# Three attention stages of a fused two-layer block: operand rows grouped by head, half-height scores and maxima in two banks, and a table for TensorE's order

**Trace summary.** The page is one execution under the profiler, slowest core; times in us unless marked ns, Lnnn a source line. Parts: engine busy times, 40 slices in busy tenths (PEclk is TensorE's granted clock), DMA queues, the critical chain, the costliest instruction groups (busy, mean ns, idle before and its releaser), DMA issues.

```text
span 152.3 us, 2981 instructions; the slowest of 8 cores (148.1 to 152.3 us)
## 1 busy us (share of the span) xinstructions
PE 137.8 (90%) x1134; PEld 82.7 (54%) x1134; DVE 79.0 (52%) x216; ACT 86.4 (57%) x202; POOL 44.5 (29%) x69
## 2 busy tenths in 40 slices
PE   7889999999999899789687989987889999899993
PEld 3669344544443344268444459833354554399993
DVE  4302798999974031539761457645968402351121
ACT  4442965596888982035896127202596784069820
POOL 8999959999970000100000010020000000100000
PEclk9999999999999999999999999999999999999988
DMA  5689920000034999840000000000000000000000
GB/s 118 146 205 283 305 76 4 0 4 0 4 103 92 157 283 313 311 161 0 4 0 0 4 0 0 4 0 0 2 0 4 2 0 4 0 0 4 0 0 17
DMA packets 7414, 9.95 MB, mean 65 GB/s; under 512 B 480, under 2 KB 4840, under 8 KB 7400
## 3 DMA queue, kind: packets, MB, share of 16 engines
q1 hardware_dynamic: 7400, 9.76, 23.1%
HBM read 9.30 MB, written 0.46 MB: 64 GB/s over the span
## 4 chain that ended last, share of the span: by engine, by line
PE 49%; issue 24%; DVE 10%; ACT 10%; DMA 3%; POOL 2%; SPq 1%; POOLq 0%; DVEq 0%; ACTq 0%
PE PS L1207 7%; PE PS L1216 7%; PE PS L990 5%; PE PS L1072 5%; ACT prob L514 5%; PE PS L1059 4%; PE PS L1035 4%; DMA pack_keys<-in_keys 3%; PE PS L927 3%; ACT Qop L500 2%; DVE mst L733 2%; PE PS L937 2%; PE PS L942 2%; POOL rs L343 2%; DVE Qop L716 1%
## 5 line engine op out<-in xcount | busy, mean ns | idle before, releaser
L514 ACT ACTIVATE prob<-PS 128x512 f32<-128x512 f32 x56 | 31.6, 597 | 7.2 <-PE PS L1059 6.3
L343 POOL TENSOR_TENSOR rs<-veps,minus_half 128x1 f32<-128x1 f32 (+1 forms) x5 | 2.9, 578 | 85.0 <-DVE veps L642 85.0
L927 PE MATMUL PS<-warm 128*128 128x512 bf16 x91 | 25.1, 400 | 0.9 <-POOL warm L363 0.9
L733 DVE TENSOR_REDUCE mst<-PS 128x2 bf16<-128x1024 f32 (+1 forms) x20 | 23.6, 1219 | 3.1 <-PE PS L1035 3.0
L1059 PE MATMUL PS<-Qop,Kop 128*128 128x128 bf16 (+1 forms) x160 | 20.0, 242 | 1.6 <-ACT prob L514 0.5
L1072 PE MATMUL PS<-prob,Vop 128*32 128x128 f32 (+1 forms) x320 | 20.0, 326 | 1.4 <-ACT osb L520 0.8
L1035 PE MATMUL PS<-Kop,Qop 128*128 128x512 bf16 (+1 forms) x64 | 17.1, 353 | 1.1 <-DVE Qop L716 0.6
L1059 PEld LDWEIGHTS PS<-Qop,Kop 128*128 128x128 bf16 x160 | 11.7, 98 | 11.6 <-ACT prob L514 5.1
L743 DVE RECIPROCAL rden<-PS 128x4 f32<-128x4 f32 (+1 forms) x12 | 2.3, 190 | 22.4 <-PE PS L1083 22.4
L927 PEld LDWEIGHTS PS<-warm 128*128 128x128 bf16 x91 | 9.2, 106 | 8.0 <-issue 2.2
L1216 PE MATMUL PS<-w2s,hid 128*128 128x128 f32 x96 | 13.3, 288 | 0.0
(11 more groups left out here) (175 smaller groups left out, 182.1 us busy)
## 6 DMA issues: line engine op xcount, KB each, us to landing
w1s<-in_w SPq DMA_DIRECT2D x1, 2064.0 KB, 12.2
w2s<-in_w SPq DMA_DIRECT2D x1, 2048.0 KB, 17.5
w1s<-in_w SPq DMA_DIRECT2D x1, 1032.0 KB, 10.0
w2s<-in_w SPq DMA_DIRECT2D x1, 1024.0 KB, 13.0
pack_middle_rows<-in_middle_rows SPq DMA_DIRECT2D x1, 520.0 KB, 9.2
pack_middle<-in_middle SPq DMA_DIRECT2D x1, 449.5 KB, 7.8
kept_k<-kparts SPq DMA_DIRECT2D x1, 384.0 KB, 3.4
Kop<-kept_k SPq DMA_DIRECT2D x2, 192.0 KB
```

Source lines behind the costliest of these rows:

```text
L514: S.activation(prob[:, u % 2, s * BANK:(s + 1) * BANK], PS[:, score_bank_of(a, u, s), :], ACT.Exp, scale=a.exp_scale).then_inc(a.exp_done, 1)
L733: V.tensor_reduce(mst[:, u, per * b:per * (b + 1)], PS[:, at:at + a.max_width, :].rearrange("p b (h k) -> p (b h) k", k=a.keys), AX.X, ALU ...
L927: mm(PS[:, bank, :], repeated(P), repeated(BANK), start=True, stop=True)
```

**Starting point.**

| what | value |
|---|---|
| time, median of 3 | 154.08 us |
| the profiled execution: its own time | 154.09 us |
| its span (slowest core; all cores 148.1 to 152.3) | 152.3 us |
| busy: TensorE, VectorE, ScalarE, GpSimd | 137.8, 79.0, 86.4, 44.5 us |
| granted TensorE clock of that core | 0.991; full until the last slices |
| cross0: first operand build to first turn of its result | 18.94 to 59.46 us |
| self: the same | 67.71 to 85.29 us |
| cross1: VectorE starts on its queries' norm, and the norm behind its projection | 100.19 and 131.94 us |
| experts 0, experts 1 (first matmul) | 89.92, 134.03 us |
| share of the chain that ended last: TensorE, issue, VectorE, ScalarE | 49%, 24%, 10%, 10% |
| GpSimd's last selection and last mask work | 9.4 and 44.7 us |

**Task.**

```python
# cross0
q = _ln(q, qn_w, qn_b) * scale          # q, k: (b, s, 16 heads, 8)
k = _ln(k, kn_w, kn_b)
attn = jnp.einsum('bihd,bjhd->bhij', q, k)
attn = jnp.where(padding_mask[:, None, None, :], attn, -jnp.inf)
p = jax.nn.softmax(attn, axis=-1)
ctx = jnp.einsum('bhij,bjhd->bihd', p, v).reshape(b, s1, c)
out = ctx @ Wo.T + bo
...
# experts of a layer
h = jax.nn.relu(jnp.einsum('nd,edf->enf', xf, W1) + b1[:, None, :])
y = jnp.einsum('enf,efd->end', h, W2) + b2[:, None, :]
out = jnp.einsum('ne,end->nd', w, y)
```

**Change tried.** Projection columns and the normalised operands are put head by head (four heads of 8 dimensions, a unit, are 32 adjacent rows). Reordering is done on the chip: VectorE copies `cmat` and `ident`, GpSimd copies the weights, and small matmuls reorder scales and biases. A selection matmul reads the 32 rows of one unit, and two or four units are interleaved, each into its own bank. `Qop` becomes a pair of heads like `Kop`; a scores or maxima matmul contracts over the 64 rows of one head, and the even and the odd head follow each other into two banks. The maxima are taken of two banks into a blank tile, turned into a whole PSUM tile and added to the query operand by VectorE, with no copy on ScalarE. The key mask is now a matmul for every key piece. ScalarE moves 11, 7 and 4 operand pieces of the three stages, VectorE 1, 1 and 0. Scores take three banks in turn. The value operand is 9 columns wide in place of 32, and GpSimd blanks no query operands. Tables set the order.

```diff
-VW = 32
+VW = DH + 1
-        Qop = [sb(f"Qop{i}", [P, H, a.nq], BF16) for i, a in enumerate(A)]
+        Qop = [sb(f"Qop{i}", [P, PAIRS, a.nq], BF16) for i, a in enumerate(A)]
+        ACT_MOVES = ((1, 2, 3, 4, 5, 7, 6, 9, 8, 11, 10), (0, 1, 3, 4, 6, 5, 7), (0, 2, 1, 3))
+        DVE_MOVES = ((0,), (2,), ())
+        TURNS_MADE = ((7, 8, 9, 10, 12, 13, 15, 16, 18, 19, 21, 22, 23, 23, 24, 24),
+                      (4, 7, 8, 8),
+                      (4, 5, 7, 9, 11, 12, 12, 12))
+        VALUES_MADE = ((0, 0, 0, 0, 1, 1, 2, 2, 3, 3, 4, 4, 5, 5, 6, 8), (0, 1, 2, 4), (0, 0, 0, 2, 3, 4, 5, 8))
+        EVACUATED = ((15, 22, 32, 32), (4, 6, 8, 8), (8, 11, 16, 16))
+        def score_place(s):
+            return (4, 5, 7)[s % 3]
...
-            def max_row(i, u, j):
-                S.copy(Qop[i][row, halves(u, j), :], PS[row, 7, 0:2 * a.nq]...).then_inc(a.row_ready, 1)
+            def max_rows(i, n, g):                                     # on VectorE
+                V.tensor_tensor(q, rows, q, ALU.add).then_inc(a.turn_done, 1)
...
+            def build(i, first, end):
+                for c in range(count):
+                    for s in range(PARTS):
+                        for n in range(first, end):
+                            rows = slice(QUAD * u, QUAD * (u + 1))
+                            last = mm(piece_bank(i, n)[:, c, :], select[kq][rows, s, pair, :], parts[i][kq][rows, s, :], ...)
...
-                    last = mm(PS[:, n % a.max_turns * a.max_width + bank, at:at + a.keys],
-                              Qop[i][:, u * HU + h, q * P:(q + 1) * P], Kop[i][:, (u * HU + h) // 2, :], start=True, stop=True)
+                    for j in range(2):
+                        last = mm(PS[:, at + j, c * a.keys:(c + 1) * a.keys], Qop[i][head_rows(j), pair, q * P:(q + 1) * P],
+                                  Kop[i][head_rows(j), pair, :], start=True, stop=True)
...
-                    last = mm(PS[:, bank, c * a.nq:(c + 1) * a.nq], Kop[i][:, (u * HU + h) // 2, kt * P:(kt + 1) * P],
-                              Qop[i][:, u * HU + h, :], start=a.mask != "full", stop=True, skip_group_check=True)
+                    for j in range(2):
+                        last = mm(PS[:, banks[j], c * a.nq:(c + 1) * a.nq], Kop[i][head_rows(j), pair, (kt + k) * P:(kt + k + 1) * P],
+                                  Qop[i][head_rows(j), pair, :], start=a.mask != "full", stop=True, skip_group_check=True)
...
             def start_cross1():
-                build_queries(2, 0)
-                keep_warm(WARM_QUERIES)
...
+                build(2, 0, 4)
+                turn_step(2, 0)
+                turn_step(2, 1)
+                bank_left(2, 6)
+                keep_warm(9, 6)
...
             pe.wait_ge(loaded["fold"], 16)
+            pe.wait_ge(orders_ready, 1)
             fold(0)
             fold(1)
...
+            small_columns()
+            pe.wait_ge(small_ready, 1)
             head_variances(0, SK)
```

More of the change, by code:

```diff
@@ L35 @@
 POOL_CONSTS = 1 + E + 2
-VW = 32
+VW = DH + 1
+K2_PLACES = tuple((quad * QUAD + 1 + block * DH, KPART[quad][block]) for quad in range(2) for block in range(PARTS))
 MASKED = -(2.0 ** 99)
@@ L66, in __init__ @@
         self.qt, self.keys = nq // P, nk * P
[L68 to L75, removed]
-        self.per_bank = BANK // self.keys
-        self.build_banks = build_banks
+        self.per_bank = BANK // self.keys
+        self.key_banks = HU // 2 // self.per_bank
+        self.groups = 2 if mask == "key" else 1
+        self.pairs = HU // 2 // self.groups
+        self.maxima = self.pairs * self.qt // self.per_bank
+        self.steps = 2 * self.nq * self.pairs * nk // (2 * BANK)
+        self.tiles = nk // self.steps
         self.pv_done, self.o_ready, self.ot_ps = shared.pv_done, shared.o_ready, shared.ot_ps
@@ L158, in build @@
         heads = AttentionSemaphores(sem)
-        A = [Phase(0, "cross0", SQ, SK // P, sem, heads, "key", ISQ, (4, 5, 6)),
-             Phase(1, "self", OWN, SQ // P, sem, heads, None, ISQ, (4, 5, 6, 7, 4, 5, 6, 0)),
-             Phase(2, "cross1", OWN, SK // P, sem, heads, "full", 1.0, (4, 7, 5, 6))]
+        A = [Phase(0, "cross0", SQ, SK // P, sem, heads, "key", ISQ),
+             Phase(1, "self", OWN, SQ // P, sem, heads, None, ISQ),
+             Phase(2, "cross1", OWN, SK // P, sem, heads, "full", 1.0)]
         gate_sems = GateSemaphores(sem)
@@ L281, in score_bank_of @@
[L281 to L292, removed]
@@ new lines, in piece_operand, with turns @@
+        def piece_operand(i, n):
+            kq, u, b, _ = PIECES[i][n]
+            a = A[i]
+            if kq:
+                return Qop[i][:, u * HU // 2:(u + 1) * HU // 2, :]
+            at = u * HU // 2 + b * a.per_bank
+            return Kop[i][:, at:at + a.per_bank, :]
+        def turns(i):
+            a, order, count = A[i], [], A[i].groups * UNITS
+            for g in range(count):
+                order += [("max", g, b) for b in range(a.maxima)]
+                late = ROWS_LATE[i]
+                if g and late and g - 1 >= ROWS_AT_ONCE[i]:
+                    order.insert(len(order) - a.maxima + late, ("rows", g - 1, 0))
+                if g < ROWS_AT_ONCE[i] or g == count - 1 or not late:
+                    order.append(("rows", g, 0))
+            return order
@@ L298, in build @@
+        TURNS = [turns(i) for i in range(3)]
+        def score_place(s):
+            return (4, 5, 7)[s % 3]
+        TOKENS_EARLY, WARM_VALUES = 2, 1
+        VALUE_BANK = (6, 6, 6, 3)
+        TOKEN_BANK = (0, 1, 2, 6)
         block = ctx.enter_context(nc.Block())
@@ L376, in _ @@
             G.tensor_copy(keep[:], keepraw[:]).then_inc(keep_ready, 1)
[L377 to L386, removed]
+            G.tensor_scalar(key_rows[:], mask0_raw[:], 1.0, -MASKED, ALU.subtract, ALU.mult).then_inc(key_rows_ready, 1)
+            G.memset(mst[:].bitcast(F32), 0.0).then_inc(mst_blank, 1)
+            pool.wait_ge(loaded["middle"], 16)
+            for n in ("wk2", "wk1", "wq1"):
+                weights_by_head(n)
             pool.wait_ge(keep_ready, 1)
@@ L399, in _ @@
             G.tensor_scalar(Kop[2][:], Kop[2][:], special[0][:], None, ALU.add).then_inc(k2_blank, 1)
+            pool.wait_ge(loaded["last"], 16)
+            weights_by_head("wq2")
             a = A[2]
@@ L473, in middle_part, with pieces, exps @@
                 S.copy(parts[i][kq][:, 1, :], rest[kq][:, 0:(a.keys, a.nq)[kq]]).then_inc(a.mid_ready[kq], 1)
-            def build_keys(i, u):
-                a = A[i]
[L478 to L493, removed]
-            def max_row(i, u, j):
[L497 to L505, removed]
+            def pieces(i, first, end):
+                for n in ACT_MOVES[i][first:end]:
+                    kq = PIECES[i][n][0]
+                    act.wait_ge(A[i].select_ps, n + 1)
+                    S.activation(piece_operand(i, n), piece_bank(i, n), ACT.Identity, bias=special[kq][:]).then_inc(A[i].act_op, 1)
+            def exps(i, s):
+                a = A[i]
+                n = s // 2
+                u, k = divmod(n, a.groups * a.steps)
+                if k == 0 and s % 2 == 0:
                     if u >= 2:
@@ new lines, in pieces, with maxima @@
+            def pieces(i, first, end):
+                for n in DVE_MOVES[i][first:end]:
+                    kq = PIECES[i][n][0]
+                    dve.wait_ge(A[i].select_ps, n + 1)
+                    V.tensor_scalar(piece_operand(i, n), piece_bank(i, n), special[kq][:], None, ALU.add).then_inc(A[i].dve_op, 1)
+            def maxima(i, n, g, b):
+                a = A[i]
+                at = n % 2 * 2
+                dve.wait_ge(a.max_ps, g * a.maxima + b + 1)
+                if a.mask == "full":
+                    for j in range(2):
+                        V.tensor_tensor_reduce(out=junk[:, at + j, :], in0=PS[:, at + j, :], in1=mask_qk[:], scale=1.0, scalar=LOWEST,
+                                               op0=ALU.add, op1=ALU.max,
+                                               accum_out=mst[:, g, b, ROW_MAX + HALF * j:ROW_MAX + HALF * j + 1]).then_inc(a.turn_done if j else a.max_cell, 1)
+                elif a.keys == BANK:
+                    V.tensor_reduce(mst[:, g, b, ROW_MAX:P:HALF], PS[:, at:at + 2, :], AX.X, ALU.max).then_inc(a.turn_done, 1)
+                else:
+                    V.tensor_reduce(mst[:, g, 0:2, ROW_MAX:P:HALF].rearrange("p a j -> p j a"),
+                                    PS[:, at:at + 2, :].rearrange("p j (a k) -> p j a k", k=a.keys),
+                                    AX.X, ALU.max).then_inc(a.turn_done, 1)
@@ L747, in normalise @@
                                 ALU.mult).then_inc(a.norm_done, 1)
[L750 removed]
             def operands_and_maxima(i):
[L753 to L772 removed]
+                moved = 0
+                for n, (what, g, b) in enumerate(TURNS[i]):
+                    pieces(i, moved, DVE_MOVED[i][n])
+                    moved = DVE_MOVED[i][n]
```

(189 more changed lines are left out.)

397 lines of the change are left out of this document (124 added, 273 removed), and 5 rows, old and new, of the table PIECES.

**Estimate beforehand.** ScalarE was to bound cross0, with VectorE close. From 154.1 us, minus 6 (cross0), 1.5 (self) and 1.5 (cross1), plus 0.3 (reordering), gave 145.4, put at 146; range 141 to 152.

**Effect.** Change in run time: +1.2%.

The changed kernel takes 156.19 us (median of 6, 154.95 to 156.82) against 154.05 us before, measured beside it: a ratio of 1.0122, 95% interval 1.0066 to 1.0179. It is 1.2% slower; 146 was forecast. The profiled execution took 156.82 us with a span of 155.0 us.

A forecast was written before the change was run, and what follows sets the result against it.

The forecast's parts named there:

- GpSimd's lighter list stays ahead of it: Ahead of cross0: GpSimd, with less to do, was to stay ahead of the extra reordering; no size of its own.
- its way to the other side: In cross0: half-height matmuls don't overlap or granted clock drops, and ScalarE's operand moves delay the first exponential; about 156 us; slower 0.10.
- The reordering ahead of cross0: Extra reordering work before cross0 was to cost 0.3 us.
- Cross0 was to save 6 us: Cross0, the largest attention: last exponential to end near 49 to 50 us against 57.3 before; about 6 us saved.
- Self was to save 1.5: Self loses row copies and half-size operand moves, keeps four maxima and eight exponentials in series; about 1.5 us saved.
- cross1 was to save 1.5: Cross1 builds four units at once but carries nine fill matmuls; about 1.5 us saved.
- TensorE's scores and maxima: In cross0, matmuls on different 64 rows run side by side: about 0.5 us a tile, TensorE about 1.1 in all.
- the new limit of cross0: ScalarE bounds cross0: operand moves, exponentials and evacuations, with the first piece built near 20.5 us.
- VectorE close behind: In cross0, 16 maxima at 1.22 us are 19.5 us; eight additions estimated at 0.4 us make 22.7.
- the ScalarE sum: Cross0: before, 19.1 us exponentials plus seven row copies, 4.0; after, 11 pieces 7.6 us, exponentials 19.1, evacuations about 1.1.

**Why the forecast of 146 us was wrong.**

The main cause of the measured outcome is a collision that the change brought about by making GpSimd's list shorter. GpSimd adds a constant to the third stage's key operand in one pass of 10.63 us. Before, this began at 27.2 us, when VectorE had made the parts of the first stage's keys and queries. With less blanking ahead of it, it began at 19.4 us and held up VectorE's last subtraction, which took 8.46 us in place of 0.69. On other cores the first key parts were done by then, and a cast or subtraction of the queries was held, for 9 to 11 us. With one wait more, which starts the pass after the query parts, and nothing else changed, the changed kernel took 145.86 us in place of 156.19, 5.1% less than the kernel before (ratio 0.9493, 0.9351 to 0.9634). Between the two profiles core 0 got 11.9 us shorter: the first operand build of cross0, the first stage, started 6.4 us earlier, cross0 itself took 3.9 us less and self, the second stage, 1.6, both with less time at the lower clock. The old kernel with the same pass moved early took 165.05 us in place of 154: the hold doesn't need the new matmuls.

**The step that failed** was "GpSimd's lighter list stays ahead of it". It asks whether GpSimd's products would be ready, and puts what its earlier work would run beside at nothing. In the trace of before the pass's start (27.16 us) and the end of VectorE's last part (20.0 us) were 7 us apart; the removed blanking of the first query operand (1.80 us), most of the value operands' (3.6 us) and of the other query operands (1.84 us) add up to 7.2 us. So the profile of before showed the starts and lengths, but not the hold itself: beside the pass VectorE ran only operations with an input in PSUM there. The Trainium skill, page "SBUF — State Buffer", section "Who interferes with whom", calls the port pair that the two engines share an exclusive lock, and says that a VectorE instruction with two SBUF inputs contends with a GpSimd instruction that reads SBUF. This case's trace agrees: a subtraction of two SBUF tensors took 8.46 us beside that pass, while in the kernel before each maximum taken from PSUM stayed at about 1.2 us beside it.

**The clock** was the second cause, and the forecast had it only as its way to the other side, tied to matmuls that would not overlap. The new matmuls contract over 64 or 32 of TensorE's 128 rows (half-height, below). They do overlap (four scores matmuls in 0.33 us in place of 0.44 for four over 128 rows), and the clock fell all the same. That way ended at about 156 us, the time measured, but by luck: nothing in it held up VectorE for 8 us. In the changed kernel TensorE stood at 1.2 GHz from 24 to 51 us on core 0, and again for about 10 us in self, there on seven of the eight cores. It fell in idle time, but stayed down through matmuls without a gap from 37 to 42 us, and rose only after the first block of value matmuls, which use all 128 rows. The slowest core of the old kernel with the pass early came back after 3 us of full-height matmuls. With the pass put later and fill matmuls over 128 rows added in the first part of cross0, all 8 cores kept the full clock there; with fills over 64 rows in the same places, five cores spent 27 or 28 us at the lower level, in a profiled execution of 158.67 us, and the fastest executions of the two took 148.76 and 154.40 us. One such core needed 47.5 us for cross0, another with the same program at full clock 37.2 us. In the changed kernel itself the price is an estimate: cross0 took 38.8 us with 22 us at the lower level, and 33.1 us on a core that, with the pass later, spent 3 us there; so 5 to 6 us. Self took 15.4 us with 10 us at the lower level, and 13.2 on the core that kept the clock; so about 2 more. The Trainium skill, page "TensorE: Matmul & The Clock Gate", section "What's actually happening", says that the throttled state is the default and that activity releases it. The traces show both levels, and busy half-height matmuls that didn't release it: with the fills over 64 rows a core was busy for 17.85 of 18 us, all at the lower level.

**The reordering ahead of cross0** was put at 0.3 us. On core 0 the held subtraction began at 20.43 us and not 18.10. Of these 2.3 us, 1.3 are small matmuls that reorder three bias columns, ahead of the keys' projection for cross1; 0.4 are that projection, which took 2.05 us in place of 1.60; and 0.6 are a key load that landed later. So the reordering cost at least 1.3 us. Why the other two grew is open.

**What was right**: the stages themselves got cheaper, though not in the terms forecast (times of core 0). Cross0 was to save 6 us and saved 1.7 at half clock, 5.6 with the pass later. Self was to save 1.5 and saved 2.2, and 3.7 with the pass later; cross1 was to save 1.5 and saved 2.7. TensorE's scores and maxima were put at 0.5 us a tile and take about 0.6 at full clock (0.33, and 0.55 for four maxima matmuls, of which two are a tile's). ScalarE was named the new limit of cross0, with VectorE close behind; in its steady part the chain of waits runs through VectorE's maxima of 1.2 us. Small slips of the ScalarE sum: cross0 has eight row copies, 4.6 us, and not seven, and its evacuations take 1.5 us and not 1.1. The sum over core 0: first build 10.1 us later (7.8 hold, 2.3 other), cross0 -1.7, self -2.2, cross1 -2.7, last experts -0.8, together +2.7 us, the difference of the spans. That the kernel without the collision takes 145.86 us, just what was forecast, is partly chance: the work ahead of cross0 costs more, the clock still falls, and self and cross1 save more (first build 3.7 us later, cross0 -5.6, self -3.7, cross1 -2.7, last experts -0.8, together -9.1 us).

Not settled: what exactly in the half-height work holds the clock down, why some cores keep it with the same work, and how much the kernel would gain at full clock throughout. The alternating order of the heads showed no gain outside the intervals: with all matmuls of one head ahead of those of the other the ratio to before was 0.9547, beside 0.9493.

**What to carry to other kernels.**

When a change shortens the list of an engine that is off the critical path, write down what its next long operation will then run beside, above all GpSimd's passes over SBUF beside VectorE's copies and two-input operations in SBUF; one wait can be worth more than the change. And when matmuls are spread over fewer rows so that they overlap, don't take a busy TensorE as a sign that its clock stays up: look at the granted clock of that stretch, core by core.

**What the runs showed of the hardware that was not expected.**

- A GpSimd tensor_scalar over bf16 in SBUF (10.63 us) held a VectorE f32 subtraction for 8.46 us and, on another core and in the old kernel, an SBUF-to-SBUF cast for 10.5 to 10.6 us; its own length hardly changed (10.63 to 10.90 us). The held subtractions ended 1.2 to 1.5 us ahead of the pass, the held casts 0.15 us behind it. Reductions from PSUM ran beside it at their usual 1.2 us.
- TensorE, busy for 17.85 of 18 us with matmuls over at most 64 rows, was granted 1.2 GHz all that time (27 or 28 us with what followed), and fell to it with hardly any idle time ahead (with the fills over 64 rows, core 3: busy 6.00 of 6 us from 20 to 26 us, then idle for 0.9 us, in which it fell; an idle gap of the same 0.87 us with fills over 128 rows left it up). In the old kernel with the pass early, the clock was back after 3 us of full-height matmuls on the slowest core.
